# Cross-attention block: score stacks of three product terms, two heads in the two halves of the partitions

**Profile.** The page is one execution under the profiler, slowest core; times in us unless marked ns, Lnnn a source line. Parts: engine busy times, 40 slices in busy tenths (PEclk is TensorE's granted clock), DMA queues, the critical chain, the costliest instruction groups (busy, mean ns, idle before and its releaser), DMA issues.

```text
span 1406.6 us, 25182 instructions
## 1 busy us (share of the span) xinstructions
PE 1304.9 (93%) x6656; PEld 794.6 (56%) x6656; DVE 997.4 (71%) x2010; ACT 903.2 (64%) x1670; POOL 376.7 (27%) x316
## 2 busy tenths in 40 slices
PE   5599998999898998999999999999998998899998
PEld 4355554555555554546465555555555444688887
DVE  3677776887676777778777877778686664666664
ACT  4176666675666666667676757676766567567664
POOL 7322222222222232323232323232221003222221
PEclk9699999999999999999999999999999999999999
DMA  4928583858484848484858584858484852222221
GB/s 114 138 52 142 115 144 91 150 110 151 104 144 100 150 88 147 107 149 108 150 115 154 108 158 96 158 112 156 104 151 83 153 127 85 76 90 75 75 89 60
DMA packets 80272, 164.54 MB, mean 117 GB/s; under 512 B 18801, under 2 KB 22385, under 8 KB 80241
## 3 DMA queue, kind: packets, MB, share of 16 engines
q1 hardware_dynamic: 75072, 162.06, 57.7%
q10 hardware_dynamic: 5168, 2.11, 0.6%
HBM read 45.10 MB, written 34.08 MB: 56 GB/s over the span
## 4 chain that ended last, share of the span: by engine, by line
PE 71%; DMA 14%; SPq 5%; issue 3%; DVE 3%; ACT 2%; ACTq 1%; POOL 0%; DVEq 0%; POOLq 0%
PE sc_ps L1090 16%; PE pv_ps L1101 14%; PE mx_ps L1077 13%; DMA stacks<-m_both 10%; SPq L267 4%; DMA stacks<-parts 3%; PE t_ps L1021 3%; PE xc_ps L1047 3%; PE t_ps L1002 2%; PE pv_ps L1157 2%; PE sc_ps L1136 2%; PE xc_ps L1157 2%; PE mx_ps L1136 2%; PE xc_ps L1198 2%; PE t_ps L1026 2%
## 5 line engine op out<-in xcount | busy, mean ns | idle before, releaser
L775 DVE TENSOR_REDUCE neg_max<-mx_ps 128x1 f32<-128x512 f32 x1012 | 656.8, 683 | 284.1 <-PE mx_ps L1077 281.5
L584 ACT ACTIVATE probs<-sc_ps 128x512 f32<-128x512 f32 x1024 | 589.6, 601 | 403.7 <-PE sc_ps L1090 400.2
L1090 PE MATMUL sc_ps<-stacks 128*128 128x512 f32 x1024 | 452.5, 443 | 53.9 <-DMA stacks<-m_both 49.8
L1077 PE MATMUL mx_ps<-stacks 126*128 126x512 f32 x1012 | 418.3, 414 | 15.5 <-DMA stacks<-parts 13.8
L1090 PEld LDWEIGHTS sc_ps<-stacks 128*128 128x128 f32 x1024 | 196.3, 192 | 271.5 <-ACT probs L584 154.9
L1101 PE MATMUL pv_ps<-probs,v_ones 128*32 128x512 f32 x2048 | 278.8, 617 | 0.9 <-ACT probs L584 0.9
L1077 PEld LDWEIGHTS mx_ps<-stacks 126*128 126x128 f32 x1012 | 195.6, 193 | 67.7 <-DVE neg_max L775 26.9
L433 POOL TENSOR_TENSOR ctx_parts<-ctx_raw,ctx_parts 128x512 fp32r<-128x512 f32 x32 | 41.5, 1297 | 407.9 <-ACT ctx_parts L562 407.9
L1101 PEld LDWEIGHTS pv_ps<-probs,v_ones 128*32 128x32 f32 x2048 | 40.6, 108 | 89.0 <-issue 64.8
L425 POOL TENSOR_TENSOR ln_parts_k<-ln_k,ln_parts_k 128x512 fp32r<-128x512 f32 x32 | 41.6, 1301 | 150.0 <-ACT ln_parts_k L558 150.0
L418 POOL TENSOR_SCALAR tok_k<-tok_k,mv_k,rstd_k 128x256 f32<-128x256 f32 x60 | 73.0, 1227 | 2.7 <-POOL rstd_k L412 2.7
(11 more groups left out here) (116 smaller groups left out, 1580.0 us busy)
## 6 DMA issues: line engine op xcount, KB each, us to landing
stacks<-parts SPq DMA_DIRECT2D x512, 128.0 KB, 4.7
ctx_scratch<-pv_sb SPq DMA_DIRECT2D x64, 256.0 KB, 4.9
kv_in<-in_ctx_dram SPq DMA_DIRECT2D x16, 512.0 KB, 6.4
x_in<-in_x_dram SPq DMA_DIRECT2D x16, 512.0 KB, 7.2
q_mid<-ln_q SPq DMA_DIRECT2D x16, 512.0 KB, 2.9
q_res<-q_mid SPq DMA_DIRECT2D x16, 512.0 KB, 4.9
ctx_raw<-ctx_scratch SPq DMA_DIRECT2D x32, 256.0 KB
inv_sum<-inv_scratch SPq DMA_DIRECT2D x32, 256.0 KB
```

The costliest lines, as they stand in the source:

```text
L584: act.activation(probs[:, s % 2, j, :], sc_ps[j % 2][:, :], ACT.Exp, scale=SCALE).then_inc(exp_done, 1)
L775: dve.tensor_reduce(neg_max[:, g % 2, 0, j * KC + c:j * KC + c + 1], source[:, :], AX_X, ALU.max, negate=True).then_inc(mx_done, 1)
L1077: pe.matmul(target[:, :], q_rows[:, c * P:(c + 1) * P], k_rows, start=True, stop=True).then_inc(mx_made, 1)
L1090: pe.matmul(sc_ps[j % 2][:, :], k_rows[:, c * P:(c + 1) * P], q_rows, start=True, stop=True).then_inc(sc_made, 1)
```

**Starting point.**

| what | value |
|---|---|
| time, median of 3 runs | 1397.03 us (1389.73 to 1404.26) |
| the profiled execution: its own time, and its span in the trace | 1408.47 us, 1406.6 us |
| PE (TensorE matmul) busy | 1304.9 us, 93% of the span |
| DVE (VectorE) busy | 997.4 us, 71% |
| ACT (ScalarE) busy | 903.2 us, 64% |
| POOL (GpSimd) busy | 376.7 us, 27% |
| granted TensorE clock, mean | 0.975 of full speed |
| DMA queue q1 (SyncE's): packets, data, share of 16 engines' span | 75072, 162.06 MB, 57.7% |
| chain of waits that ended last, by engine | PE 71%, DMA 14%, SPq 5%, issue 3%, DVE 3% |
| of it, by line | score matmuls 16%, probabilities by values 14%, maximum matmuls 13%, placing the maxima 10%, issue of the stack fills 4% |

**Task.**

```python
q  = layer_norm(transpose(x + pos));  kv = layer_norm(transpose(ctx + pos))
Q, K, V = split(q @ Wq), split(kv @ Wk), split(kv @ Wv)      # [16, 16 heads, 512, 16]
attn = einsum('bhqd,bhkd->bhqk', Q, K) / sqrt(16)
ctx  = einsum('bhqk,bhkd->bhqd', softmax(attn), V)
r = ctx @ Wo + q
out = transpose(gelu(layer_norm(r) @ W1 + b1) @ W2 + b2 + r)
```

**Patch.** The stack of a head keeps three of the four products (hi by hi, hi by lo, lo by hi) and fits into 64 partitions: 48 rows of products, then the two rows of the maximum. Two heads share a tile, one in partitions 0 to 63, one in 64 to 127. A score matmul contracts 50 rows and a maximum matmul 48, and neighbouring ones in the program read opposite halves: within a pair the maximum matmul takes the other head (`j ^ 1`), and the columns of the maxima are renumbered to suit. A group's stacks are filled by 12 DMAs of 64 KB in place of 8 of 128 KB, and its maxima placed by two DMAs in place of one. The steps at which the work of neighbouring batches is threaded in stay as they are. Some clearing of stack rows at the start goes away, and the feed-forward part gets one buffer of its own.

```diff
-TERMS = 4
-REST = TERMS * D
-MROW = P - 2
+TERMS = 3
+HALF = P // 2
+MROW = TERMS * D
...
-    STACK = TERMS * DMA
+    STACK = TERMS * CT * DMA
...
+    def column(j, c):
+        return (j % CT * PAIR + j // CT) * KC + c
...
-        stacks = sb("stacks", [P, NG, 2, PAIR, CT, T], F32R)
+        stacks = sb("stacks", [P, NG, 2, PAIR, T], F32R)
+        act_lo_1 = sb("act_lo_1", [P, FT, T], F32R)
...
                     for i in range(PAIR):
                         rows = slice((g * PAIR + i) * D, (g * PAIR + i + 1) * D)
-                        for kp in range(2):
-                            for qp in range(2):
-                                to = (2 * kp + qp) * D
-                                sp.dma_start(stacks[to:to + D, g, :, i, :, :].bitcast(F32),
-                                             parts[rows, kp:qp + 3:qp + 2 - kp, :, :].bitcast(F32)
+                        for t in range(CT):
+                            for term, (kp, qp) in enumerate(((0, 0), (0, 1), (1, 0))):
+                                to = t * HALF + term * D
+                                sp.dma_start(stacks[to:to + D, g, :, i, :].bitcast(F32),
+                                             parts[rows, kp:qp + 3:qp + 2 - kp, t, :].bitcast(F32)
                                              ).then_inc(stacked[PAIR * g + i], DMA)
...
                     act.wait_ge(mlo_done, b * NG + g + 1)
-                    act.dma_start(stacks[MROW:MROW + 2, g, 1, :, :, :].bitcast(F32),
-                                 m_both[:, :].bitcast(F32)).then_inc(m_placed[g], DMA)
+                    for part in range(2):
+                        act.dma_start(stacks[MROW + part:P:HALF, g, 1, :, :].bitcast(F32),
+                                     m_both[part * HG * KC:(part + 1) * HG * KC, :].bitcast(F32)
+                                     ).then_inc(m_placed[g], DMA)
...
-                    dve.tensor_reduce(neg_max[:, g % 2, 0, j * KC + c:j * KC + c + 1], source[:, :],
+                    dve.tensor_reduce(neg_max[:, g % 2, 0, column(j ^ 1, c):column(j ^ 1, c) + 1], source[:, :],
                                       AX_X, ALU.max, negate=True).then_inc(mx_done, 1)
...
-                    k_rows, q_rows = (stacks[0:MROW, g, n, j // CT, j % CT, :] for n in (0, 1))
+                    rows = slice((j ^ 1) % CT * HALF, (j ^ 1) % CT * HALF + MROW)
+                    k_rows, q_rows = (stacks[rows, g, n, j // CT, :] for n in (0, 1))
                     pe.matmul(target[:, :], q_rows[:, c * P:(c + 1) * P], k_rows,
                               start=True, stop=True).then_inc(mx_made, 1)
...
                     if c == 0 and j == 0:
-                        pe.wait_ge(m_placed[g], b * DMA + DMA)
+                        pe.wait_ge(m_placed[g], (b + 1) * 2 * DMA)
...
-                    k_rows, q_rows = (stacks[:, g, n, j // CT, j % CT, :] for n in (0, 1))
+                    rows = slice(j % CT * HALF, j % CT * HALF + MROW + 2)
+                    k_rows, q_rows = (stacks[rows, g, n, j // CT, :] for n in (0, 1))
                     pe.matmul(sc_ps[j % 2][:, :], k_rows[:, c * P:(c + 1) * P], q_rows,
                               start=True, stop=True).then_inc(sc_made, 1)
```

More of the change, by code:

```diff
@@ L202, in xattn_kernel @@
         h_full, act_full = ln["k"], probs[:, 0]
-        h_hi, h_lo = stacks[:, 0, 0, 0], stacks[:, 0, 1, 0]
-        act_hi = [stacks[:, 1 + i, 0].rearrange("p i t n -> p (i t) n") for i in range(2)]
-        act_lo = [stacks[:, 1 + i, 1].rearrange("p i t n -> p (i t) n") for i in range(2)]
+        h_hi, h_lo = stacks[:, 0, 0], stacks[:, 0, 1]
+        act_hi = [stacks[:, 1 + i].rearrange("p k i n -> p (k i) n") for i in range(2)]
+        act_lo = [stacks[:, 3].rearrange("p k i n -> p (k i) n"), act_lo_1[:, :, :]]
         up_ps, down_ps = sc_ps + mx_ps, [pv_ps, xc_ps]
@@ L261, in fill_stack @@
                         wait_apart(sp, sc_made, unit_of(b, (g + 1) * KC, 0) - UNITS)
+                    else:
+                        sp.wait_ge(cleared, CT)
                     for i in range(PAIR):
                         rows = slice((g * PAIR + i) * D, (g * PAIR + i + 1) * D)
-                        for kp in range(2):
-                            for qp in range(2):
-                                to = (2 * kp + qp) * D
-                                sp.dma_start(stacks[to:to + D, g, :, i, :, :].bitcast(F32),
-                                             parts[rows, kp:qp + 3:qp + 2 - kp, :, :].bitcast(F32)
+                        for t in range(CT):
[3 more added lines that the diff above has]
+                                             parts[rows, kp:qp + 3:qp + 2 - kp, t, :].bitcast(F32)
                                              ).then_inc(stacked[PAIR * g + i], DMA)
@@ L454, in _ @@
                 pool.wait_ge(consts, 6)
-                pool.memset(stacks[REST:P, 0, 1].bitcast(F32), 0.0).then_inc(cleared, 1)
-                pool.memset(stacks[REST:P, 0:2, 0].bitcast(F32), 1.0).then_inc(cleared, 1)
+                for t in range(CT):
+                    ones = slice(t * HALF + HALF // 2, (t + 1) * HALF)
+                    pool.memset(stacks[ones, :, 0].bitcast(F32), 1.0).then_inc(cleared, 1)
                 pool.wait_ge(cleared, 2)
@@ L463, in _ @@
                         ln_rest(0, n, t)
-                pool.wait_ge(rest_done["q"], 2)
-                pool.memset(stacks[REST:P, 2:NG, 0].bitcast(F32), 1.0).then_inc(cleared, 1)
-                pool.wait_ge(cleared, 3)
                 add_pos(1, "k")
                 add_pos(1, "q")
-                pool.wait_ge(pos_added["q"], 2)
-                pool.memset(stacks[REST:P, 1:NG, 1].bitcast(F32), 0.0).then_inc(cleared, 1)
-                pool.wait_ge(cleared, 4)
                 tokens(1)
@@ L792, in split_max @@
                     if g >= 1:
-                        dve.wait_ge(m_placed[g - 1], b * DMA + DMA)
+                        dve.wait_ge(m_placed[g - 1], (b + 1) * 2 * DMA)
                     elif not first:
-                        dve.wait_ge(m_placed[NG - 1], b * DMA)
+                        dve.wait_ge(m_placed[NG - 1], b * 2 * DMA)
                     dve.wait_ge(mhi_done, b * NG + g + 1)
@@ L1282, in _ @@
                             transpose_max(0, 0, first=True)
-                    if q == KC - 1:
-                        pe.wait_ge(cleared, 4)
                 batch(0, first=True)
```

**Estimate beforehand.** TensorE was taken to set the pace in the attention stage, about 1090 of 1406.6 us. Of a 236 us ceiling, 128 us was counted as saved, feed-forward unchanged, giving 1268 us as likeliest, range 1200 to 1345.

**After the run.** Run time went up by 6.0%.

The changed kernel takes 1479.27 us (median of 4 runs, 1476.58 to 1481.8) against 1393.74 us for the kernel before (4 runs): 1.060 times as long, with a 95% interval of 1.053 to 1.067. The profiled execution has a span of 1475.1 us.

The account below looks back on a forecast made before the run.

Parts of the forecast that it names:

- its sentence on the handover: Attention stage: waits for the placed maxima, 44.8 us, are DMA latency and stay, perhaps longer with two DMAs.
- its one rival on that side: Stack fills: 12 DMAs costing the same each make a fill 11.5 us, kernel about 1458 us; slower by over 1% at 0.1.
- 0.5 us of a step, 128 us: Attention steps: the part of the 0.92 us per step (236 us in 256 steps, the ceiling) expected to come through.
- That they run together: Score and maximum matmuls of a pair: the second starts almost with the first, taking 0.23 us out of each pair.
- the loop through the banks: Attention steps: two banks of each kind make every VectorE reduction and exponential wait for the one before, limiting the gain; unsized.

**Why the prediction was wrong.**

The forecast was 1268 us (1397 less 128 us, which is 1269), faster by 128 us; the kernel takes 1479 us and is slower by 6%.

**The main cause of the outcome** is the handover of the row maxima to the score matmuls, at two of the four groups of a batch: the maxima are put into the stacks by DMA, and the group's first score matmul waits for that. Placed by two DMAs 0.55 us apart, and with bulk loads moved ahead of them, the maxima came later: TensorE's wait for them grew from 44.8 to 112.9 us, and behind those waits its granted clock fell (289 us of the run at the lower of two levels, against 72 before). With the scores left without the maxima and without that wait the changed kernel takes 1314 us, 165 us less; the kernel before gains only 22 us from the same edit.

**It is two causes, shown apart.** At the second group's handover two loads of 512 KB stand in front: issued 1.75 us after the placement before the change, 0.85 us ahead of it now. The shorter fills let the stores that SyncE waits for ahead of these loads land in 2.7 us in place of 4.9. With the loads held back until the placement has landed, the step up to that handover fell from 7.74 to 4.34 us and the kernel to 1419.69 us. At the third group's handover it is the second placing DMA, issued behind the broadcast of the inverse sums: its first packet came 3.94 us after its issue, where the first DMA's came after 2.63. With one placing DMA (the rest part of the maximum left out) the step up to that handover fell from 7.32 to 4.74 us and the kernel to 1396.94 us. With both edits it takes 1357.42 us, 3% less than the kernel before. And two placing DMAs alone, put into the kernel before, made it 1504.61 us, though they were cut into more packets than the change's. The Trainium skill, in "DMA: Bandwidth & Descriptors", section "Issuing engines are not separate DMA queues", says that DMAs started by the scalar and the sync engine end up on the same 16 DMA engines and interleave. The trace agrees: the first packet of ScalarE's 8 KB placement started 4.01 us after the issue with SyncE's loads in front, 1.76 us with them behind.

**The step of the prediction that failed** is its sentence on the handover: that these waits, 44.8 us, "are DMA latency and stay, perhaps longer with two DMAs to wait for". It gave their growth no term in the sum. They grew by 68 us in TensorE's own waits alone, to 112.9 us. The trace of the kernel before had what was needed to see it: a placement issued 1.75 us ahead of bulk loads, and loads that SyncE issues only after a store behind the fills has landed. A latency was taken as a constant, though the DMA engines were shared with the bulk transfers. A slower kernel was expected from the fills alone, so its one rival on that side failed as well.

**The gain was mis-sized as well.** The sum counted 0.5 us of a step, 128 us, as a little over half of the matmul stream that the pairs hide. That they run together was right: 86% of the pairs at full clock start within 0.1 us of each other. But with the wait taken away in both kernels, the change is worth 60 us (1374.21 against 1314.02), and about half of that comes from the fills, for which the kernel before had to wait (6.38 against 4.22 us in one step of 16). All other steps together gained 2.0 us of a batch, an estimate of 32 us in 16 batches; as far as these two kernels show, the pairs themselves gave no more. One of the 16 steps at full clock went from 3.78 to 3.79 us in one batch: there the projection matmuls threaded in waited 0.41 us until VectorE had emptied their bank. In a step of the changed kernel without the wait the links are value matmuls, score matmul, exponential, ScalarE's copy of a result, exponential and the next score matmul, one after the other through two banks. The prediction named the loop through the banks and still counted half the stream. The Trainium skill, in "TensorEngine Tiling (Array Packing)", section "PSUM Bottleneck", warns that tiling speeds up TensorE but not the emptying of PSUM, which may become the bottleneck. The trace agrees: a score matmul at 609.66 us starts 0.05 us after the exponential of 0.60 us that frees its bank.

**The fear for the slow side was the wrong one.** It was that each of the 12 smaller DMAs of a fill costs as much as each of the 8 large ones, which would make a fill 11.5 us. The 12 took 7.95 us against 7.66 us for the 8, and landed in 2.4 us against 4.7 us each; it was their being quicker that moved the loads.

**The lower clock** followed the long waits. In the 5 us after one of 3.40 us the granted clock was 0.66 in the mean, part at the lower and part at the upper of its two levels, 1.2 and 2.4 GHz; at the same place before, after a wait of 0.77 us, 1.00. Over the whole run the trace's records show 289 us at the lower level against 72 us before, and without the wait for the maxima the mean is back at 0.976. The steps behind the two handovers are longer by 0.77, 0.67 and 0.61 us, which in 16 batches makes about 33 us: an estimate, since no run held the clock and kept the waits.

**What stays open**: why the second placing DMA is late, that is, how the DMA engines order the two among SyncE's packets. At the third group's handover its last packet came 5.3 us after the first issue whether the DMAs filled one partition each or two, but their order was not tried in any other way. Nor was a placing of both parts by one DMA into the new stacks.

**What to carry to other kernels.**

A small DMA that hands over a result on the critical path shares the DMA engines with the bulk transfers. Before you split it or shorten what runs beside it, write down which bulk issue comes next to it in time, since a quicker fill can move a load from behind it to in front. And a matmul stream that overlaps saves only where TensorE is a link of the chain: take the time from one group to the next and follow what each start waited for, before you count streams.

**What the runs showed of the hardware that was not expected.**

Two DMAs of 8 KB, issued 0.55 us apart beside bulk transfers, cost far more than one of 16 KB: in the kernel before, whose data stayed the same, the last packet at the third group's handover came 5.25 us after the first issue in place of 3.57 us, and the kernel took 7% longer (with 30 more packets for each placement). In the changed kernel, where the two DMAs add only 2 packets, the first was through 3.01 us after its issue there and the second 5.27 us after that same issue. One DMA of a stack fill, 64 KB in runs of 2 KB, was issued in 0.59 us in the median and landed in 2.4 us; one of 128 KB in runs of 4 KB took 0.88 us and 4.7 us, with the same number of runs in both.
